# Attention's product with V's low part in 64-row tiles of TensorE

## The chip, the cores and the metric

The kernel runs on one core of a Trainium2 chip. The metric is the device time of one execution in microseconds (us), as the median of several executions. The engines are PE (TensorE's products, with its weight loads as PEld), DVE (VectorE), ACT (ScalarE), POOL (GpSimd) and SP (SyncE, which issues the DMAs).

## The reference

One decoder layer over 32 batches of 64 tokens with 512 features, all in float32: self-attention with 32 query heads in 8 groups, cross attention over a context, and a feed-forward part with signed weights and routed scales. After each of the three comes a residual sum and a layer norm. The change touches the self-attention alone:

```python
q = (x @ Wq).reshape(B, T, H, D).transpose(0, 2, 1, 3)
k = (x @ Wk).reshape(B, T, G, D).transpose(0, 2, 1, 3)
v = (x @ Wv).reshape(B, T, G, D).transpose(0, 2, 1, 3)
q = _apply_rope(q, cos, sin)
k = _apply_rope(k, cos, sin)
qg = q.reshape(B, G, rep, T, D)
scores = jnp.einsum('bgrtd,bgsd->bgrts', qg, k) * D ** (-0.5)
scores = jnp.where(causal, scores, -jnp.inf)
probs = jax.nn.softmax(scores, axis=-1)
out = jnp.einsum('bgrts,bgsd->bgrtd', probs, v)
out = out.reshape(B, H, T, D).transpose(0, 2, 1, 3).reshape(B, T, H * D)
return out @ Wo + bo
```

Here T is 64, D is 128, H is 32, G is 8 and rep is 4.

## The kernel before

The large products are made in a shorter float format (fp32r) from split operands: a number is its high part, rounded to fp32r, plus a low part, the rest. A product of two numbers is then high by high, high by low and low by high.

The first part of the kernel, self-attention, is 32 iterations of one loop: 8 groups of heads (g), and for each 4 chunks (c) of 512 tokens, which is 8 batches, or 4 pairs of batches (r). Iteration n = 4g + c. In an iteration each engine has a written order of instructions, tied to the other engines' by semaphores:

- PE projects K, four Q and V of chunk n (`project`, 12 products of 512 columns each; tile j is K for j = 0, a Q head for j = 1 to 4, V for j = 5). Between tiles 3 and 4 it transposes the probabilities of the chunk before (`turn_probs`). After V it makes the products of probabilities and V for the chunk before (`attention_b`, which calls `mix` for each pair r), transposes V (L426), makes the scores of chunk n (`score`, L383) and projects the attention's output for the chunk before (`out_project`, L369 to L371).
- ACT copies halves of K and Q for the rotation (`swap`, which writes `swapped`), the high part of the transposed probabilities (`turn_high`, which writes `pt`), V (`v_turn`, `v_high`), the high part of the mixed output (`mixed_high`, which writes `o_high`) and makes the exponentials.
- DVE multiplies by the cosine (`times_cos`, which writes `by_cos`), makes the low parts (`turn_low`, `mixed_low`, `values_low`, all through one helper whose line is L832), the rest of the softmax (`shift`, `sums`, `normalise_probs`) and the residual sums (`add`). `shift` ends with two subtractions (L897) whose inputs both lie in SBUF.
- POOL finishes the rotation (`rotate`: by the sine, L1206, and the sum, L1214, which writes `k_rot` or `q_rot`). At the last chunk of a group (c = 3) it also makes six low parts of the next group's weights (`split_w_low`, L1194), and DVE makes the high parts between its `times_cos`.

`score` waits for all five rotated tiles of its iteration. `out_project` for pair r waits for the low part `o_low` of that pair, and from r = 2 on for the residual sum of pair r - 2, which frees its bank of PSUM.

For a pair r of batches, `pt` has 128 rows: the 64 source positions of a batch twice, once as the high part of the transposed probabilities and once as the low part. In batch b the high part stands in rows 64b to 64b + 63, the low part in the others. `v_high` holds V's high part in both halves of the rows, so that one product adds both parts of the probabilities. `v_low` holds V's low part in rows 64b to 64b + 63 and zeros in the others, set once at the start, so that a product over 128 rows gives V's low part by the probabilities' high part.

After the 32 iterations `finish` runs the last chunk's attention with the first products of the second part (cross attention and feed-forward, over 16 tiles of 128 tokens), which follows.

## Time and profile before

| | before |
|---|---|
| median of 3 executions | 1266.17 us (1265.28 to 1268.17) |
| the profiled execution's own time | 1269.57 us |
| its span in the trace | 1267.8 us |
| PE busy | 1209.8 us (95%) |
| PE weight loads | 1013.0 us (80%) |
| DVE busy | 847.9 us (67%) |
| ACT busy | 565.0 us (45%) |
| POOL busy | 652.8 us (51%) |
| busy share of PE, 500 to 800 us | 299.83 of 300.00 us |

The times of all rows come from the profiled execution, whose clock starts at the first instruction; 1.77 us of its own time lie outside the span. The ends of products in the trace are modelled, so that a product of 512 columns is shown with 0.39 us while the next one starts 0.23 us after it: what counts for PE is the distance between starts.

### The profile page before, as it was taken

What the parts mean: (1) busy time and instruction counts of PE and PEld (TensorE: products, weight loads), DVE (VectorE), ACT (ScalarE), POOL (GpSimd) and SP (SyncE); (2) the same over time, 40 slices, a digit from 0 to 9 for tenths busy, and PEclk for the clock granted to TensorE, in tenths of its full rate; (3) what the DMA queues carried; (4) which work ended last, traced back from release to release, by engine and by line L of the source; (5) the groups of instructions that cost most, each with busy time, mean ns of one, the idle gap of its engine ahead of it and who ended that gap; (6) DMA issues with size and microseconds to landing.
All of it is one profiled execution on the core that took longest, in us unless ns stands there. A gap on an engine that the chain in (4) does not pass through costs nothing.

```text
span 1267.8 us, 24797 instructions
## 1 busy us (share of the span) xinstructions
PE 1209.8 (95%) x9952; PEld 1013.0 (80%) x9952; DVE 847.9 (67%) x1405; ACT 565.0 (45%) x994; POOL 652.8 (51%) x626
## 2 busy tenths in 40 slices
PE   7899999999999999999999999999999999688885
PEld 6688888888888888888888888888888887576664
DVE  6666765666567655766566657665666558799973
ACT  4444444444444444444444444444444444355542
POOL 5855844364436443645464546454555432367764
PEclk9999999999999999999999999999999999899986
DMA  6100110001000010001000100010000002111110
GB/s 229 53 2 1 39 51 1 1 34 38 14 1 34 1 51 1 26 10 50 1 1 34 51 1 1 34 51 1 1 34 1 1 1 72 36 36 53 60 36 34
DMA packets 12930, 37.20 MB, mean 29 GB/s; under 512 B 2784, under 2 KB 3424, under 8 KB 10896
## 3 DMA queue, kind: packets, MB, share of 16 engines
q1 hardware_dynamic: 12816, 35.61, 8.1%
q8 instruction: 80, 1.31, 0.4%
q14 instruction: 34, 0.28, 0.1%
HBM read 31.41 MB, written 4.19 MB: 28 GB/s over the span
## 4 chain that ended last, share of the span: by engine, by line
PE 80%; DVE 11%; issue 4%; POOL 3%; ACT 1%; DMA 0%; DVEq 0%; SPq 0%; POOLq 0%; ACTq 0%
PE ps L335 14%; PE ps L337 14%; PE ps L336 14%; PE ps L369 9%; PE ps L371 8%; PE ps L370 8%; PE ps L383 5%; PE ps L359 2%; PE ps L360 2%; PE ps L346 2%; DVE prob L897 1%; DVE stats L946 1%; PE ps L426 1%; DVE xsum L1008 1%; POOL rstd L1261 1%
## 5 line engine op out<-in xcount | busy, mean ns | idle before, releaser
L1206 POOL TENSOR_TENSOR swapped<-swapped,const 128x512 f32<-128x512 f32 x160 | 207.1, 1295 | 347.9 <-ACT swapped L642 344.1
L642 ACT ACTIVATE swapped<-ps 64x512 f32<-64x512 f32 x320 | 189.8, 593 | 384.0 <-PE ps L337 381.4
L335 PE MATMUL ps<-x_high,w_high 128*128 128x512 f32 x768 | 304.1, 396 | 4.3 <-DVE by_cos L877 2.3
L336 PE MATMUL ps<-x_low,w_high 128*128 128x512 f32 x768 | 300.7, 392 | 0.0
L337 PE MATMUL ps<-x_high,w_low 128*128 128x512 f32 x768 | 300.7, 392 | 0.0
L877 DVE TENSOR_TENSOR by_cos<-ps,const 128x512 f32<-128x512 f32 x160 | 110.7, 692 | 249.8 <-ACT swapped L642 186.0
L369 PE MATMUL ps<-wo_high,o_high 128*128 128x512 f32 x512 | 204.2, 399 | 0.4
L371 PE MATMUL ps<-wo_high,o_low 128*128 128x512 f32 x512 | 199.8, 390 | 0.0
L370 PE MATMUL ps<-wo_low,o_high 128*128 128x512 f32 x512 | 199.6, 390 | 0.0
L1214 POOL TENSOR_TENSOR q_rot<-by_cos,swapped 128x512 f32<-128x512 f32 x128 | 167.8, 1311 | 11.7 <-DVE by_cos L877 2.3
L335 PEld LDWEIGHTS ps<-x_high,w_high 128*128 128x128 f32 x768 | 145.2, 189 | 34.2 <-DVE by_cos L877 2.8
L337 PEld LDWEIGHTS ps<-x_high,w_low 128*128 128x128 f32 x768 | 145.1, 189 | 30.3
L336 PEld LDWEIGHTS ps<-x_low,w_high 128*128 128x128 f32 x768 | 145.4, 189 | 28.9
L642 ACT ACTIVATE o_high<-ps 128x512 fp32r<-128x512 f32 x128 | 72.8, 598 | 112.1 <-PE ps L371 111.7
L369 PEld LDWEIGHTS ps<-wo_high,o_high 128*128 128x128 f32 x512 | 96.2, 188 | 24.5 <-DVE o_low L832 3.4
L371 PEld LDWEIGHTS ps<-wo_high,o_low 128*128 128x128 f32 x512 | 96.1, 188 | 20.5
L832 DVE TENSOR_TENSOR o_low<-ps,o_high 128x512 fp32r<-128x512 f32 x128 | 85.3, 687 | 40.6 <-ACT o_high L642 40.6
L370 PEld LDWEIGHTS ps<-wo_low,o_high 128*128 128x128 f32 x512 | 96.3, 188 | 18.7
L941 DVE TENSOR_TENSOR resid<-ps,resid 128x512 f32<-128x512 f32 x128 | 87.3, 686 | 22.7 <-PE ps L371 21.4
L832 DVE TENSOR_TENSOR pt<-ps,pt 64x512 fp32r<-64x512 f32 x128 | 88.1, 688 | 15.4 <-ACT pt L642 13.3
L642 ACT ACTIVATE v_high<-ps 64x512 fp32r<-64x512 f32 x128 | 75.7, 592 | 26.3 <-PE ps L426 25.2
L1194 POOL TENSOR_TENSOR w_low<-stage,w_high 128x512 fp32r<-128x512 f32 x48 | 64.2, 1365 | 44.7 <-DVE w_high L840 33.5
(107 smaller groups left out, 1756.5 us busy)
## 6 DMA issues: line engine op xcount, KB each, us to landing
stage<-in_wqkv SPq DMA_DIRECT2D x7, 1536.0 KB, 6.6
stage<-in_wo SPq DMA_DIRECT2D x8, 1024.0 KB, 4.9
ctx_t<-in_ctx SPq DMA_DIRECT2D x16, 256.0 KB, 2.8
out<-final SPq DMA_DIRECT2D x16, 256.0 KB, 2.4
resid<-in_x SPq DMA_DIRECT2D x3, 1024.0 KB, 12.7
stage<-in_wqkv SPq DMA_DIRECT2D x1, 1280.0 KB, 8.5
resid<-in_x SPq DMA_DIRECT2D x4, 256.0 KB, 4.2
raw_w<-in_f_w SPq DMA_DIRECT2D x1, 1024.0 KB
```

Source lines behind the costliest of these rows:

```text
L335: mm(acc, w_high[:, k, cols], x_high[:, k, tok], start=(k == 0), stop=False)
L336: mm(acc, w_high[:, k, cols], x_low[:, k, tok], start=False, stop=False)
L337: last = mm(acc, w_low[:, k, cols], x_high[:, k, tok], start=False, stop=(k == KT - 1))
L369: mm(acc, o_high[:, r % 2, h, :], wo_high[:, h, :], start=(h == 0), stop=False)
L370: mm(acc, o_high[:, r % 2, h, :], wo_low[:, h, :], start=False, stop=False)
L371: last = mm(acc, o_low[:, r % 2, h, :], wo_high[:, h, :], start=False, stop=(h == REP - 1))
L642: return nc.scalar.activation(dst, src, ACT.Copy)
L832: return v.tensor_tensor(dst, src, high, ALU.subtract)
L877: v.tensor_tensor(by_cos[:, slot, :].rearrange("p (b t) -> p b t", t=T), ps[:, bank, :].rearrange("p (b t) -> p b t", t=T), cos.unsqueeze( ...
L941: v.tensor_tensor(tile, ps[:, BANK_ACC + r % 2, :], tile, ALU.add).then_inc(resid_added, 1)
L1206: gp.tensor_tensor(part, part, sin.unsqueeze(1).to_broadcast([P, 8, T]), ALU.mult)\
L1214: gp.tensor_tensor(dst, by_cos[:, slot, :].rearrange("p (b t) -> p b t", t=T), part, ALU.add).then_inc(rotated, 1)
```

## The change

The product with `v_low` is made over 64 rows in place of 128. `mix` becomes `mix_high`, which makes the product with `v_high` over 128 rows as before, and `mix_low`, which makes the products with `v_low` for two pairs r at once: that of the even pair from rows 0 to 63, that of the odd pair from rows 64 to 127, one after the other in the program and into different banks of PSUM. `mix_low` stands behind the transposes of V in the loop.

So that the operands stand in these rows, the probabilities' high part is now in rows 0 to 63 for even pairs and in rows 64 to 127 for odd ones, whatever the batch b; `v_low` is written in the same halves and its zeros are no longer needed (the memset and its semaphore go). `turn_high` on ACT and `turn_low` on DVE wrote two pairs with one instruction; as the halves now differ between an even and an odd pair, each makes two instructions of 256 columns in place of one of 512. The same holds for `values_low` on DVE. Since two accumulations in one bank are open at once, only the first product in a bank clears it.

```diff
+        def high_rows(q):
+
+            return slice(q * T, (q + 1) * T)
...
-            def mix(m, r):
-
-                bank = (BANK_ACC, BANK_ACC + 1, BANK_TURN, BANK_TURN + 1)[r]
+            def mix_bank(r):
+                return ps[:, (BANK_ACC, BANK_ACC + 1, BANK_TURN, BANK_TURN + 1)[r], :]
+
+            def mix_high(m, r):
+
                 pe.wait_ge(pt_low_done, 2 * m + r // 2 + 1)
+                for b in range(2):
+                    mm(mix_bank(r)[:, b * 2 * P:(b + 1) * 2 * P], v_high[:, r, b, :], pt[:, r, b, :],
+                       start=(b == 0), stop=False, skip_group_check=True)
+
+            def mix_low(m, h):
+
 
                 pe.wait_ge(v_low_done, m + 1)
                 for b in range(2):
-                    acc = ps[:, bank, b * 2 * P:(b + 1) * 2 * P]
-                    mm(acc, v_high[:, r, b, :], pt[:, r, b, :], start=True, stop=False)
-                    last = mm(acc, v_low[:, r, b, :], pt[:, r, b, :], start=False, stop=True)
-                last.then_inc(mixed, 1)
+                    for q in range(2):
+                        r = 2 * h + q
+                        last = mm(mix_bank(r)[:, b * 2 * P:(b + 1) * 2 * P], v_low[high_rows(q), r, b, :],
+                                  pt[high_rows(q), r, b, :], start=False, stop=True, skip_group_check=True)
+                        if b == 1:
+                            last.then_inc(mixed, 1)
...
                 for r in range(PAIRS):
-                    mix(m, r)
+                    mix_high(m, r)
...
                 last.then_inc(v_turned, 1)
+                if not first:
+                    mix_low(m, 0)
+                    mix_low(m, 1)
                 if first:
                     pe.wait_ge(x_low_done, TILES)
                 score(n, first)
...
                 attention_b(m)
+                mix_low(m, 0)
+                mix_low(m, 1)
                 project_v(1)
...
                         rows = slice(b * T, (b + 1) * T)
-                        last = copy(pt[rows, 2 * h:2 * h + 2, b, :],
-                                    ps[rows, BANK_TURN + h, :].rearrange("p (q j) -> p q j", q=2))
+                        for q in range(2):
+                            last = copy(pt[high_rows(q), 2 * h + q, b, :], ps[rows, BANK_TURN + h, q * 2 * P:(q + 1) * 2 * P])
...
-            v.memset(v_low[:, :, :, :].bitcast(F32), 0.0).then_inc(zeroed, 1)
...
-                        rows, others = slice(b * T, (b + 1) * T), slice((1 - b) * T, (2 - b) * T)
-                        last = low(pt[others, 2 * h:2 * h + 2, b, :],
-                                   ps[rows, BANK_TURN + h, :].rearrange("p (q j) -> p q j", q=2),
-                                   pt[rows, 2 * h:2 * h + 2, b, :].bitcast(F32))
+                        rows = slice(b * T, (b + 1) * T)
+                        for q in range(2):
+                            last = low(pt[high_rows(1 - q), 2 * h + q, b, :],
+                                       ps[rows, BANK_TURN + h, q * 2 * P:(q + 1) * 2 * P],
+                                       pt[high_rows(q), 2 * h + q, b, :].bitcast(F32))
...
                 for b in range(2):
                     rows = slice(b * T, (b + 1) * T)
-                    last = low(v_low[rows, :, b, :], ps[rows, BANK_PROJ, :].rearrange("p (r d) -> p r d", r=PAIRS),
-                               v_high[rows, :, b, :].bitcast(F32))
+                    turned = ps[rows, BANK_PROJ, :].rearrange("p (h q d) -> p h q d", h=2, q=2)
+                    high = v_high[rows, :, b, :].bitcast(F32).rearrange("p (h q) d -> p h q d", q=2)
+                    for q in range(2):
+                        dst = v_low[high_rows(q), :, b, :].rearrange("p (h q) d -> p h q d", q=2)
+                        last = low(dst[:, :, q, :], turned[:, :, q, :], high[:, :, q, :])
```

On PE, the place between V's projection and the output's is this before, in iteration 1 (L359 and L360 alternate, 8 times each, and the last two of these 16 rows stand here; L426 are the transposes of V, L383 the scores, L369 begins the output's projection):

```order
L359 MATMUL ps<-pt,v_high 128x256
L360 MATMUL ps<-pt,v_low 128x256
L426 MATMUL ps<-const,v_turn 128x128 x4
L383 MATMUL ps<-k_rot,q_rot 64x64 x32
L369 MATMUL ps<-wo_high,o_high 128x512
```

In the changed kernel the same place reads so, whole (lines have new numbers: L362 is the product with `v_high`, L372 that with `v_low`, L440 the transposes, L397 the scores, L383 the output's projection):

```order
L341 MATMUL ps<-x_high,w_low 128x512
L362 MATMUL ps<-pt,v_high 128x256 x8
L440 MATMUL ps<-const,v_turn 128x128 x4
L372 MATMUL ps<-pt,v_low 128x256 x8
L397 MATMUL ps<-k_rot,q_rot 64x64 x32
L383 MATMUL ps<-wo_high,o_high 128x512
```

The eight products with `v_low` are still eight instructions of 256 columns, but of 64 rows each, and they have moved from between the others to a place between the transposes and the scores.

On DVE, from the residual sums of one iteration to the scores' mask of the next, before:

```order
L832 TENSOR_TENSOR v_low<-ps,v_high 64x4x128 x2
L941 TENSOR_TENSOR resid<-ps,resid 128x512
L832 TENSOR_TENSOR o_low<-ps,o_high 128x2x4x64
L905 TENSOR_REDUCE row_sum<-prob 128x8 x2
L909 RECIPROCAL row_inv<-row_sum 128x8 x2
L915 TENSOR_TENSOR prob<-prob,row_inv 128x512 x2
L941 TENSOR_TENSOR resid<-ps,resid 128x512 x2
L877 TENSOR_TENSOR by_cos<-ps,const 128x512 x4
L832 TENSOR_TENSOR pt<-ps,pt 64x2x256 x4
L877 TENSOR_TENSOR by_cos<-ps,const 128x512
L832 TENSOR_TENSOR o_low<-ps,o_high 128x2x4x64 x2
L887 TENSOR_TENSOR prob<-ps,const 128x512 x2
```

And in the changed kernel:

```order
L850 TENSOR_TENSOR v_low<-ps,v_high 64x2x128 x4
L960 TENSOR_TENSOR resid<-ps,resid 128x512
L850 TENSOR_TENSOR o_low<-ps,o_high 128x2x4x64
L923 TENSOR_REDUCE row_sum<-prob 128x8 x2
L927 RECIPROCAL row_inv<-row_sum 128x8 x2
L933 TENSOR_TENSOR prob<-prob,row_inv 128x512 x2
L960 TENSOR_TENSOR resid<-ps,resid 128x512 x2
L895 TENSOR_TENSOR by_cos<-ps,const 128x512 x4
L850 TENSOR_TENSOR pt<-ps,pt 64x256 x8
L895 TENSOR_TENSOR by_cos<-ps,const 128x512
L850 TENSOR_TENSOR o_low<-ps,o_high 128x2x4x64 x2
L905 TENSOR_TENSOR prob<-ps,const 128x512 x2
```

The order is the same; the rows that write `v_low` and `pt` have twice as many instructions of half the width. ACT is changed in the same way at `pt`, which stands between the fourth and the fifth pair of its copies for the rotation:

```order
L661 ACTIVATE swapped<-ps 64x512 x8
L661 ACTIVATE pt<-ps 64x256 x8
L661 ACTIVATE swapped<-ps 64x512 x2
L661 ACTIVATE v_turn<-ps 128x512
L661 ACTIVATE o_high<-ps 128x2x4x64 x2
```

In place of the second row there were four instructions, `L642 ACTIVATE pt<-ps 64x2x256 x4`.

## Rows read from the trace of the kernel before

**Rows 1.** The page's chain that ended last: share of the span by engine.

```profile
PE 80%; DVE 11%; issue 4%; POOL 3%; ACT 1%; DMA 0%; DVEq 0%; SPq 0%; POOLq 0%; ACTq 0%
```

**Rows 2.** Timeline of PE, iteration 16: start, length (us), engine, line, instruction, count.

```profile
553.80 0.28 PE L359 MATMUL ps<-pt,v_high 128*128 128x256 f32 x1
...
555.71 0.60 PE L426 MATMUL ps<-const,v_turn 128*128 128x128 f32 x4
556.24 2.09 PE L383 MATMUL ps<-k_rot,q_rot 128*64 128x64 f32 x64
558.25 0.50 PE L369 MATMUL ps<-wo_high,o_high 128*128 128x512 f32 x1
```

**Rows 3.** Timelines of ACT, DVE and POOL over the same iteration.

```profile
548.89 2.42 ACT L642 ACTIVATE pt<-ps 64x512 fp32r<-64x512 f32 x4
551.33 1.20 ACT L642 ACTIVATE swapped<-ps 64x512 f32<-64x512 f32 x2
...
550.12 2.81 DVE L832 TENSOR_TENSOR pt<-ps,pt 64x512 fp32r<-64x512 f32 x4 [0.53 <-ACT pt L642]
552.96 0.69 DVE L877 TENSOR_TENSOR by_cos<-ps,const 128x512 f32<-128x512 f32 x1
...
560.16 1.28 DVE L897 TENSOR_TENSOR prob<-prob,row_max 128x512 f32<-128x512 f32 x2
...
553.97 1.30 POOL L1214 TENSOR_TENSOR q_rot<-by_cos,swapped 128x512 f32<-128x512 f32 x1
```

**Rows 4.** Groups by line and timeline of PE: products in 64x64 tiles of the second part.

```profile
L457 PE MATMUL ps<-ctx_t,blocks 64*64 64x256 f32 x128 | 11.4, 428 | 0.0
...
1150.15 0.61 PE L457 MATMUL ps<-ctx_t,blocks 64*64 64x256 f32 x8
```

**Rows 5.** Groups by line, shapes apart: ACT and DVE at several widths.

```profile
L642 ACT ACTIVATE pt<-ps 64x512 fp32r<-64x512 f32 x128 | 76.0, 594 | 6.1 <-PE ps L346 3.8
...
L642 ACT ACTIVATE routing_turn<-ps 96x128 fp32r<-96x128 f32 x16 | 4.1, 258 | 4.4 <-PE ps L560 4.4
...
L832 DVE TENSOR_TENSOR pt<-ps,pt 64x512 fp32r<-64x512 f32 x128 | 88.1, 688 | 15.4 <-ACT pt L642 13.3
...
L1023 DVE TENSOR_REDUCE r_max<-ps 128x1 f32<-128x8 f32 x16 | 2.2, 137 | 3.2 <-PE ps L552 3.2
```

**Rows 6.** Timelines of PE, DVE and POOL over iteration 15, the last of a group.

```profile
523.21 2.09 PE L383 MATMUL ps<-k_rot,q_rot 128*64 128x64 f32 x64
...
531.01 0.50 PE L369 MATMUL ps<-wo_high,o_high 128*128 128x512 f32 x1
...
533.87 0.39 PE L369 MATMUL ps<-wo_high,o_high 128*128 128x512 f32 x1
...
520.36 0.69 DVE L877 TENSOR_TENSOR by_cos<-ps,const 128x512 f32<-128x512 f32 x1
...
527.13 2.63 DVE L897 TENSOR_TENSOR prob<-prob,row_max 128x512 f32<-128x512 f32 x2
...
530.88 1.38 DVE L832 TENSOR_TENSOR v_low<-ps,v_high 64x512 fp32r<-64x512 f32 x2
...
532.90 0.68 DVE L832 TENSOR_TENSOR o_low<-ps,o_high 128x512 fp32r<-128x512 f32 x1
...
521.20 1.35 POOL L1214 TENSOR_TENSOR q_rot<-by_cos,swapped 128x512 f32<-128x512 f32 x1 [0.32 <-DVE by_cos L877]
522.50 6.71 POOL L1194 TENSOR_TENSOR w_low<-stage,w_high 128x512 fp32r<-128x512 f32 x5
```

**Rows 7.** Timelines of PE and DVE after the last iteration.

```profile
1065.44 0.39 PE L359 MATMUL ps<-pt,v_high 128*128 128x256 f32 x1 [0.19 <-DVE pt L832]
...
1067.17 0.50 PE L369 MATMUL ps<-wo_high,o_high 128*128 128x512 f32 x1
...
1062.57 2.81 DVE L832 TENSOR_TENSOR pt<-ps,pt 64x512 fp32r<-64x512 f32 x4 [0.55 <-ACT pt L642]
```

**Rows 8.** Groups of PE by line: the first product of each projection, and its waits.

```profile
L335 PE MATMUL ps<-x_high,w_high 128*128 128x512 f32 x768 | 304.1, 396 | 4.3 <-DVE by_cos L877 2.3 <-DVE x_low L832 1.4 <-DVE v_low L832 0.5
```

More of the change, by code:

```diff
@@ L166, in decoder_layer @@
         x_turned, x_high_done, x_low_done = sem("x_turned"), sem("x_high_done"), sem("x_low_done")
-        zeroed, biased = sem("zeroed"), sem("biased")
+        biased = sem("biased")
         w_high_done, w_low_done = sem("w_high_done"), sem("w_low_done")
@@ L1061, in sign_tile, with values_low @@
                 v.tensor_tensor(sign_w[:, k, :], raw_w[:, k, :], below[:, :], ALU.subtract).then_inc(sign_step, 1)
-            def values_low(n, first):
+            def values_low(n):
                 dve.wait_ge(v_high_done, n + 1)
-                if first:
-                    dve.wait_ge(zeroed, 1)
                 for b in range(2):
                     rows = slice(b * T, (b + 1) * T)
-                    last = low(v_low[rows, :, b, :], ps[rows, BANK_PROJ, :].rearrange("p (r d) -> p r d", r=PAIRS),
-                               v_high[rows, :, b, :].bitcast(F32))
+                    turned = ps[rows, BANK_PROJ, :].rearrange("p (h q d) -> p h q d", h=2, q=2)
[3 more added lines that the diff above has]
+                        last = low(dst[:, :, q, :], turned[:, :, q, :], high[:, :, q, :])
                 last.then_inc(v_low_done, 1)
@@ L1105, in iteration @@
                 if first:
-                    values_low(n, first)
+                    values_low(n)
                 shift(n)
@@ L1112, in iteration @@
                     mixed_low(m, 2)
-                    values_low(n, first)
+                    values_low(n)
                 if not first:
```

## The prediction

> **What bounds the kernel.** I read the chain that ended last first: PE holds 80% of it and issue 4% [rows 1]. Then the timeline of one iteration in the middle. In iteration 16 PE begins the 16 products of probabilities and V at 553.80 us, the transposes of V at 555.71, the scores at 556.24 and the output's projection at 558.25 [rows 2], and none of these rows shows idle time. So the first part is bound by what PE streams, and a product taken off PE is worth its distance to the next one, as long as nothing that PE waits for comes later than PE itself. The 16 products take 555.71 - 553.80 = 1.91 us, 0.12 each: those with V's low part hold PE for 8 x 0.12 = 0.96 us in each of 31 iterations.
>
> Next I read what stands close behind PE. The scores wait for the fifth rotated tile. It is made by a chain over three engines [rows 3]: ACT copies the probabilities' high part (four instructions, 2.42 us from 548.89) and only then the halves of tile 4 (from 551.33 to 552.53); DVE makes the probabilities' low part (2.81 us from 550.12) and only then tile 4's product with the cosine (552.96 to 553.65); POOL adds (553.97 to 555.27). The scores begin at 556.24, so this chain has 0.97 us of slack, and the change lengthens the instructions at its head while it shortens PE's way to the scores.
>
> **PE's side of the change.** Removed: the 0.96 us of full-height products. Added: the same eight as four pairs. I take a pair as one, 0.12 us, so 0.48 in all. No row of the first part shows 64-row tiles in fp32r. The nearest are the 64x64 tiles of the second part: eight products of 256 columns lie within 0.61 us where one is shown with 0.43 [rows 4], so the seven others add 0.18 us together, where eight one after the other at 0.12 each would add 0.84. Bounds for the four pairs: 0.48 (both tiles at once) and 0.96 (in turn). I choose the lower, since tiles that differ only in their rows do run at once in rows 4.
>
> Moved: the pairs now stand between transposes (128 rows) and scores (64 columns), so there is one more change of tile shape. Its price has two parts. From the transposes' start to the scores there are 0.53 us, while four transposes at (0.60 - 0.27) / 3 = 0.11, with 0.27 for the last alone, need 0.44: 0.09 us for draining. The first product after a change of shape is shown with 0.50 us [rows 2] where one in the stream has 0.39 [rows 6]: 0.11 us for a weight load that is not hidden. I take 0.20; it could be 0.09 (drain alone). The Trainium skill, "TensorEngine Tiling (Array Packing)", section Key Properties, says that a change of tiling mode, unlike a change of tile within a mode, drains TensorE: a rule that speaks against this change. "TensorE: Matmul & The Clock Gate", step 4 (drain), puts a drain at about 128 cycles, as an estimate 0.05 us; the trace shows more.
>
> So PE itself could reach the scores 0.96 - 0.48 - 0.20 = 0.28 us earlier, at 555.96.
>
> **The cost on ACT and DVE.** An ACT copy takes 594 ns at 512 columns and 258 at 128 [rows 5]; on that line one of 256 takes about 370. Four of 512 take 2.42 us, so there are 15 ns between them, and eight of 256 take 8 x 0.385 = 3.07 us: 0.65 more. On DVE 64x512 takes 688 ns, and the reduction of 8 columns from PSUM 137 [rows 5]: 1.09 ns per column, about 410 at 256 columns. With the 19 ns between instructions that 2.81 us for four show, eight take 8 x 0.43 = 3.44 us: 0.63 more. Bounds: no fixed cost at all, then nothing is added; nothing saved by the smaller width, then 2.4 us and 2.8 us are added. The 258 and the 137 ns are rows of their own engines and close to the middle, so I keep my values. `values_low` becomes four of 0.43, 1.72 in place of 1.38 us: 0.34 more.
>
> **An iteration without weights to split (24 of 31).** DVE's first half waits for ACT's first half, four copies of 0.385 in place of two of 0.6, 0.33 us later. So tile 4's cosine product ends 0.33 + 0.63 = 0.96 later, at 554.61. POOL starts 0.15 after it (521.05 to 521.20 in [rows 6]) at 554.76, ends at 556.06, and PE follows 0.06 later (DVE's end at 1065.38 to 1065.44 in [rows 7]): scores at 556.12, not at 555.96. Of the 0.28 us, 0.16 become a wait for `q_rot`, and 0.12 are left. V's transposes also wait for this cosine product and would start at 553.80 + 0.96 = 554.76, which hides it. 24 x 0.12 = 2.9 us gained. The output's low parts come about 1.3 us later than before since PE finishes the mix later, but `out_project` starts only at 558.1; this is hidden.
>
> **An iteration that splits weights (7: c = 3 of groups 0 to 6).** Here DVE begins the low parts late anyway, and only 0.63 us count. The cosine product ends at 521.05 + 0.63 = 521.68, POOL's sum runs from 521.83 to 523.18, the scores start at 523.24: nothing gained, where they started at 523.21 [rows 6]. Behind the sum POOL has five `split_w_low` queued, 6.71 us from 522.50, and these now start 0.63 later. DVE's two subtractions of `shift` start at 527.13 and take 2.63 us, while in iteration 16, where POOL is free, they take 1.28 [rows 3, 6]: they end only after POOL's fifth at 529.21. With POOL 0.63 later they end 0.63 later, and behind them on DVE are a residual sum and the low part that PE's third `out_project` waits for; it starts at 531.01 now (PE stands there a little already) and would start at 531.64. Then `values_low`, 0.34 longer, meets a slack of 533.87 - 533.58 - 0.06 = 0.23 before the fourth `out_project` [rows 6]: 0.11 more. Per iteration 0.63 + 0.11 = 0.74, in seven 5.2 us lost.
>
> **The ends.** After the last iteration PE waits for the low parts (it starts the second half at 1065.44, right after DVE's 1065.38 [rows 7]). DVE's end moves by 0.33 + 0.63 to 1066.34; PE then makes four high products (0.48), changes shape (0.20), makes the second pair (begins 0.12 later, result 0.28 later); ACT's copy and DVE's low part take 0.60 and 0.69 with 0.05 before each, and 0.06 to PE: 1068.94 in place of 1067.17, 1.8 us lost. In iteration 0 PE waits 0.5 us in all for `v_low` [rows 8]: 0.3 more. The memset at the start goes, in the shade of the first DMAs: nothing.
>
> **Sum.** -2.9 + 5.2 + 1.8 + 0.3 = +4.4 us. The profiled execution took 1269.57 us (span 1267.8 and 1.8 around it), 3.4 over the median of the runs; I carry the sum to the median: 1266.2 + 4.4 = 1270.6 us.
>
> **Rivals.**
> - PE's gain comes through (the other side). If 256 columns cost little more than half of 512, the chain to `q_rot` keeps its slack. It decides below 0.97 - 0.28 - 0.06 = 0.63 us of delay for `q_rot` (I expect 0.79). At no delay PE gains 0.28 in 31 iterations, 8.7 us: 1257.5; near the threshold, with part of the losses, 1263. For it: the prices at 256 columns are interpolated. Against: both engines' short instructions show a fixed part of 140 to 170 ns. By the skill's drain of 0.05 us, above, this case would give 31 x 0.43 = 13.3 us: 1253.
> - The tiles run in turn. Then the four pairs take 0.96 us and PE reaches the scores at 556.44, 0.20 later than before: 24 x 0.20 = 4.8 lost in place of 2.9 gained, 5.2 + 1.8 + 0.5 + 0.3 as above: +12.6, 1278.8. For it: rows 4 are products that give their columns at a slower rate. Against: rows 4. The skill's "TensorE: Matmul & The Clock Gate", Part 3, reports 3.07 times the speed for four row tiles at 512 columns, which would make the pairs as an estimate some 0.15 us longer in all and leave the sum as it is; no run here shows it yet.
> - The collision moves away. If DVE's subtractions get in before POOL's fourth or fifth `split_w_low`, the seven iterations cost 0.03 each: -2.9 + 0.2 + 2.1 = -0.6, 1265.6. For it: the order is settled by a few tenths of a us. Against: POOL's instructions stand back to back over DVE's whole stretch. The skill, "SBUF - State Buffer", section on who interferes with whom, says that a VectorE operation with two inputs in SBUF and a GpSimd one exclude each other, and that the one that starts first holds the ports; the 2.63 against 1.28 us agree.
>
> **How the numbers follow.** Chances: forecast 0.57 (its own range 1267.5 to 1274), gain comes through 0.18 (1256 to 1263.5), in turn 0.12 (1276 to 1282), collision gone 0.13 (1264 to 1267.5). A measurement here tells some 0.2%, 2.5 us, from no change. Faster by more: 0.18 and a little of the last, 0.20. Within: most of the last and the low edge of the forecast, 0.16. Slower: 0.64. The range from 1260.5 to 1278 leaves out most of the first rival and half of the second.
>
> **What would show it.** Right: `v_low` products in pairs of starts a few ns apart, four pairs in about 0.48 us; an idle time before the scores put down to `q_rot` in most iterations; distances between iterations of about 32.57 where they were 32.69, and some 0.7 more than before in seven of them, with a longer wait at the third `out_project`; ACT's copies near 370 ns, DVE's near 410. Wrong: scores without a wait, pairs 0.12 us apart within themselves, or no longer subtractions beside POOL. The forecast fails most easily in the seven iterations: they carry 5.2 of the 4.4 us.

## The result, and the profile after

The changed kernel takes 1275.38 us (median of 4, 1274.78 to 1276.43) where the kernel before takes 1266.81 us (median of 4, 1265.28 to 1268.17): a ratio of 1.0069, 95% interval 1.0051 to 1.0086, 8.6 us slower. The profiled execution took 1274.78 us with a span of 1273.0 us.

The page of the changed kernel: busy time of each engine with its share and its instructions, and the chain that ended last. The chain answers to [rows 1].

```profile
PE 1204.8 (95%) x9952; PEld 996.6 (78%) x9952; DVE 875.1 (69%) x1596; ACT 585.3 (46%) x1122; POOL 652.7 (51%) x626
...
PE 62%; DVE 20%; issue 7%; POOL 5%; ACT 4%; DMA 1%; SPq 0%; DVEq 0%; POOLq 0%; ACTq 0%
```

PE is 5.0 us less busy than before, DVE 27.2 and ACT 20.3 us more, with 191 and 128 more instructions, and the span is 5.2 us longer. PE's share of the chain fell from 80% to 62%: the chain now leaves PE in places where it used to stay on it.

The timelines of iteration 16, PE first, then ACT, DVE and POOL. They answer to [rows 2] and [rows 3].

```profile
554.96 1.11 PE L362 MATMUL ps<-pt,v_high 128*128 128x256 f32 x8
555.91 0.64 PE L440 MATMUL ps<-const,v_turn 128*128 128x128 f32 x4
556.48 0.74 PE L372 MATMUL ps<-pt,v_low 64*128 64x256 f32 x8
557.32 2.08 PE L397 MATMUL ps<-k_rot,q_rot 128*64 128x64 f32 x64
559.33 0.50 PE L383 MATMUL ps<-wo_high,o_high 128*128 128x512 f32 x1
...
550.05 3.12 ACT L661 ACTIVATE pt<-ps 64x256 fp32r<-64x256 f32 x8
553.20 1.20 ACT L661 ACTIVATE swapped<-ps 64x512 f32<-64x512 f32 x2
...
551.63 3.49 DVE L850 TENSOR_TENSOR pt<-ps,pt 64x256 fp32r<-64x256 f32 x8 [0.88 <-ACT pt L661]
555.15 0.69 DVE L895 TENSOR_TENSOR by_cos<-ps,const 128x512 f32<-128x512 f32 x1
...
561.24 1.28 DVE L915 TENSOR_TENSOR prob<-prob,row_max 128x512 f32<-128x512 f32 x2
...
555.98 1.28 POOL L1234 TENSOR_TENSOR q_rot<-by_cos,swapped 128x512 f32<-128x512 f32 x1 [0.22 <-DVE by_cos L895]
```

The way from the first product of the mix to the scores is 557.32 - 554.96 = 2.36 us; in [rows 2] it was 2.44. The eight low products, which alternate between the two halves of the array's rows, have starts at 1.525 and 1.528 us after the mix's first start, then 1.748 and 1.752, 1.865 and 1.868, 1.983 and 1.987: pairs 3 to 4 ns apart, 0.22 us from the first to the second and 0.12 from there on. ACT's eight copies take 3.12 us, DVE's eight low parts 3.49. Tile 4's cosine product ends at 555.84, POOL starts 0.14 later, ends at 557.26, and the scores start 0.06 after that. The row of the scores shows no idle time, because the modelled length of the low products (0.74 us) runs to 557.22; that they wait is seen from POOL's end, and from the experiment that takes the wait away.

Iteration 15, which splits weights: PE, DVE and POOL. The rows answer to [rows 6].

```profile
523.49 2.09 PE L397 MATMUL ps<-k_rot,q_rot 128*64 128x64 f32 x64
...
531.93 0.50 PE L383 MATMUL ps<-wo_high,o_high 128*128 128x512 f32 x1 [0.68 <-DVE o_low L850]
...
534.89 0.50 PE L383 MATMUL ps<-wo_high,o_high 128*128 128x512 f32 x1
...
537.75 0.39 PE L339 MATMUL ps<-x_high,w_high 128*128 128x512 f32 x1
...
521.28 0.69 DVE L895 TENSOR_TENSOR by_cos<-ps,const 128x512 f32<-128x512 f32 x1
...
527.42 3.26 DVE L915 TENSOR_TENSOR prob<-prob,row_max 128x512 f32<-128x512 f32 x2
...
531.20 0.67 DVE L850 TENSOR_TENSOR o_low<-ps,o_high 128x512 fp32r<-128x512 f32 x1
531.80 1.72 DVE L850 TENSOR_TENSOR v_low<-ps,v_high 64x256 fp32r<-64x256 f32 x4
...
522.12 1.32 POOL L1234 TENSOR_TENSOR q_rot<-by_cos,swapped 128x512 f32<-128x512 f32 x1 [0.31 <-DVE by_cos L895]
523.40 6.73 POOL L1214 TENSOR_TENSOR w_low<-stage,w_high 128x512 fp32r<-128x512 f32 x5
```

DVE's two subtractions take 3.26 us, POOL's fifth `split_w_low` ends at 530.13, and the third `out_project` waits 0.68 us for DVE's low part. The row of PE's waits over the whole span (us in all, times, longest) shows that the same happens seven times:

```profile
PE ps L383 <- DVE o_low L850: 4.8, 7, 0.7
```

After the last iteration: PE's timeline, which answers to [rows 7].

```profile
1067.97 1.06 PE L362 MATMUL ps<-pt,v_high 128*128 128x256 f32 x4 [2.11 <-DVE pt L850]
1069.64 1.22 PE L362 MATMUL ps<-pt,v_high 128*128 128x256 f32 x4 [0.61 <-DVE pt L850]
1070.79 1.22 PE L372 MATMUL ps<-pt,v_low 64*128 64x256 f32 x8
...
1073.00 0.79 PE L383 MATMUL ps<-wo_high,o_high 128*128 128x512 f32 x1
```

The same stretch in windows (length, busy time of PE, PEld, DVE, ACT, POOL with instructions, granted clock of TensorE, DMA share, GB/s):

```profile
1066.00:1068.00 2.00, 0.03 (x1) 0.06 (x1) 1.90 (x6) 1.92 (x6) 0.00 (x0) 1.00 0.49 123
1068.00:1070.00 2.00, 1.39 (x5) 1.09 (x6) 1.93 (x5) 0.29 (x1) 0.00 (x0) 0.53 0.02 8
1070.00:1072.00 2.00, 2.00 (x16) 1.55 (x15) 0.31 (x1) 0.38 (x1) 0.00 (x0) 0.50 0.00 0
1072.00:1074.00 2.00, 2.00 (x12) 1.08 (x11) 1.75 (x3) 0.71 (x2) 0.00 (x0) 0.50 0.00 0
1074.00:1076.00 2.00, 2.00 (x8) 1.61 (x7) 1.66 (x5) 0.00 (x0) 1.48 (x3) 0.76 0.00 0
1076.00:1078.00 2.00, 2.00 (x10) 1.65 (x10) 0.91 (x2) 1.55 (x3) 1.84 (x3) 1.00 0.01 4
```

PE waits 2.11 and then 0.61 us for probabilities, and from about 1068.2 to 1075 us the granted clock stands at half (1.2 of 2.4 GHz): four high products are shown with 1.22 us where four before them, begun at full speed, have 1.06, and a projection's first product with 0.79 where 0.50 is usual. In the kernel before the clock stayed at 1.00 over this stretch, of which one window:

```profile
1066.00:1068.00 2.00, 2.00 (x18) 1.34 (x17) 1.97 (x5) 0.00 (x0) 0.00 (x0) 1.00 0.03 8
```

**Where the time went.** I measure the loop by the distance from the first product of one iteration's projection to that of the next, and the end by the distance from iteration 31's first product to the first product of the cross attention's scores, which follow `out_project`. "Others" are the iterations that split no weights.

| kernel | others, us | splitting, us | end, us |
|---|---|---|---|
| before | 32.69 | 33.05 | 51.18 |
| changed | 32.62 | 33.96 | 54.75 |

23 of the others (iteration 0 has no mix) give 23 x 0.07 = 1.6 us back, the seven splitting ones cost 7 x 0.91 = 6.4, the end 3.6: +8.4 us, where 8.6 were measured.

### The profile page after: what moved, and what is told of

It reads as the page before. It is cut to its first block, busy times and chain, and to the rows that moved or that the text cites. A ratio compares the mean times of both kernels' runs of the same rounds, so it can differ in the third digit from the quotient of the medians.

```text
span 1273.0 us, 25018 instructions
## 1 busy us (share of the span) xinstructions
PE 1204.8 (95%) x9952; PEld 996.6 (78%) x9952; DVE 875.1 (69%) x1596; ACT 585.3 (46%) x1122; POOL 652.7 (51%) x626
## 4 chain that ended last, share of the span: by engine, by line
PE 62%; DVE 20%; issue 7%; POOL 5%; ACT 4%; DMA 1%; SPq 0%; DVEq 0%; POOLq 0%; ACTq 0%
PE ps L341 10%; PE ps L339 10%; PE ps L340 10%; PE ps L383 9%; PE ps L385 8%; PE ps L384 8%; DVE pt L850 6%; PE ps L397 4%; ACT pt L661 3%; POOL q_rot L1234 2%; DVE prob L915 2%; DVE by_cos L895 1%; DVE stats L965 1%; DVE o_low L850 1%; DVE prob L905 1%
## 5 line engine op out<-in xcount | busy, mean ns | idle before, releaser
L383 PE MATMUL ps<-wo_high,o_high 128*128 128x512 f32 x512 | 205.7, 402 | 4.8 <-DVE o_low L850 4.8
L850 DVE TENSOR_TENSOR pt<-ps,pt 64x256 fp32r<-64x256 f32 x256 | 108.1, 422 | 25.0 <-ACT pt L661 21.2
L383 PEld LDWEIGHTS ps<-wo_high,o_high 128*128 128x128 f32 x512 | 96.2, 188 | 32.3 <-DVE o_low L850 11.5
L661 ACT ACTIVATE pt<-ps 64x256 fp32r<-64x256 f32 x256 | 96.9, 379 | 8.1 <-issue 4.4
```

Of the source, the lines that this page charges most:

```text
L383: mm(acc, o_high[:, r % 2, h, :], wo_high[:, h, :], start=(h == 0), stop=False)
L661: return nc.scalar.activation(dst, src, ACT.Copy)
L850: return v.tensor_tensor(dst, src, high, ALU.subtract)
```

## The experiments

Lines in the rows of variants shift by one to a few against the changed kernel, since the variants differ in length; the code's names tell them apart.

**The kernel before once more.** No edit.

> The kernel before once more, for a second profile of it. In the first profile the stretch from iteration 0 to iteration 2 (starts 10.81 to 77.53 us) held 2.5 us more than that of the changed kernel (10.72 to 75.56), although the change adds work there. Theory: an accident of that one execution, which is 3 us above the median of its kernel; here iteration 2 starts near 74.5 us and the span is near 1264 us. Rival: the stretch is always so long in the kernel before, iteration 2 starts at 77.5 us and the span is near 1268 us; then the changed kernel gains something at the start that I have not seen.

Measured: 1268.86 us in one execution, span 1266.9; distances 32.69 and 33.05, end 51.17. The loop and the end repeat to 0.01 us. What varies from execution to execution is the start: iteration 2 begins at 77.53 us in the execution of [rows 2] and at 75.78 here, between the 74.5 expected and the 77.5 of the rival, so neither is shown; over all traces it lies between 74.6 and 78.1 us. The windows of both at that place (columns as above) differ in the granted clock, 0.72 against 1.00:

```profile
48.00:54.00 6.00, 5.50 (x17) 4.37 (x18) 5.39 (x8) 1.77 (x4) 5.21 (x4) 0.72 0.00 0
```

```profile
48.00:54.00 6.00, 5.60 (x25) 4.59 (x26) 5.47 (x9) 2.02 (x4) 5.84 (x5) 1.00 0.00 0
```

So single spans are compared from iteration 2 on, and verdicts come from the medians.

**The copies alone, halves side by side.** The kernel before, with each copy of `turn_high`, `turn_low` and `values_low` cut in two, but rows and places as before. Both halves of the same rows follow each other.

```diff
                     for b in range(2):
                         rows = slice(b * T, (b + 1) * T)
-                        last = copy(pt[rows, 2 * h:2 * h + 2, b, :],
-                                    ps[rows, BANK_TURN + h, :].rearrange("p (q j) -> p q j", q=2))
+                        for q in range(2):
+                            last = copy(pt[rows, 2 * h + q, b, :],
+                                        ps[rows, BANK_TURN + h, q * 2 * P:(q + 1) * 2 * P])
```

> The kernel before, with only the copies halved: turn_high, turn_low and values_low in instructions of 64x256 at the old places, products of V as before. Theory: q_rot comes 0.8 us later, which the 0.97 us of slack hide in 24 iterations (distance stays 32.69 us); the seven that split weights go from 33.04 to about 33.9 us (POOL's low parts of the weights later, DVE's subtractions of shift behind them, the third out_project 0.6 to 0.7 us later, the fourth 0.1 more, 0.1 for a weight load that is not hidden): 6.2 us; the end 1 us, the start 0.3: 7.5 us slower, about 1274 us. Rival (the tiles cost it): within 1 us of before.

Measured: 1272.21 us, ratio 1.0018 (1.0005 to 1.003); distances 32.69 and 33.38. The sign was right and the size wrong: 33.9 was expected in the splitting iterations. ACT's and DVE's rows in iteration 15 say why:

```profile
514.00 2.65 ACT L642 ACTIVATE pt<-ps 64x256 fp32r<-64x256 f32 x8
...
515.67 3.09 DVE L833 TENSOR_TENSOR pt<-ps,pt 64x256 fp32r<-64x256 f32 x8
...
525.26 2.93 DVE L898 TENSOR_TENSOR prob<-prob,row_max 128x512 f32<-128x512 f32 x2
```

One instruction still takes 373 ns on ACT and 418 on DVE, but eight take 2.65 and 3.09 us, not 8 x 0.373 = 2.98 and 8 x 0.418 = 3.34: two in a row that read the same rows and write the same rows start 0.28 us apart on ACT and 0.34 on DVE, so they overlap by 0.10 and 0.08 us. In the changed kernel the rows that are written change with every instruction, and the starts are 0.39 and 0.43 us apart. Hence the next one. The time itself is known less well than its distances: in the twelve executions, eight with a mean granted clock of 0.976 took 1270.95 to 1273.87 us and four at 0.981 to 0.982 took 1267.53 to 1269.01, and the trace is of one of the four.

**The copies alone, rows alternating.** The same edit with the loops over q and b exchanged, in all three places:

```diff
-                    for b in range(2):
-                        rows = slice(b * T, (b + 1) * T)
-                        last = copy(pt[rows, 2 * h:2 * h + 2, b, :],
-                                    ps[rows, BANK_TURN + h, :].rearrange("p (q j) -> p q j", q=2))
+                    for q in range(2):
+                        for b in range(2):
+                            rows = slice(b * T, (b + 1) * T)
+                            last = copy(pt[rows, 2 * h + q, b, :],
+                                        ps[rows, BANK_TURN + h, q * 2 * P:(q + 1) * 2 * P])
```

> e2_halved_copies with the eight instructions of turn_high and turn_low in another order, so that each one works on other rows than the one ahead of it, as in the changed kernel. In e2_halved_copies eight of DVE took 3.09 us and eight of ACT 2.65, in the changed kernel 3.49 and 3.12. Theory: instructions on the same rows overlap a little, and those on other rows don't; here 3.49 and 3.12 us again, q_rot later by 0.8 us, the seven distances at 33.8 to 33.96 in place of 33.38 us, 3 to 4 us slower than e2_halved_copies and about 7 us slower than before (1.005). Rival (the copies are slower in the changed kernel because they read and write at different rows): 3.09 and 2.65 us as in e2_halved_copies, and the same time as there.

Measured: 1276.20 us, ratio 1.0061 (1.0046 to 1.0076); distances 32.69 and 33.96, end 52.20. The rows of ACT and DVE:

```profile
517.05 3.13 ACT L642 ACTIVATE pt<-ps 64x256 fp32r<-64x256 f32 x8
...
518.72 3.49 DVE L833 TENSOR_TENSOR pt<-ps,pt 64x256 fp32r<-64x256 f32 x8
...
528.39 3.25 DVE L898 TENSOR_TENSOR prob<-prob,row_max 128x512 f32<-128x512 f32 x2
```

3.13, 3.49 and 3.25 us are the changed kernel's 3.12, 3.49 and 3.26. The copies alone, without any tile, give the whole 0.91 us of the splitting iterations and nearly the whole of the slowdown. They cost nothing in the others, where the chain to `q_rot` had 0.97 us of slack.

**The tiles alone.** The changed kernel with V's batches in another order, so that each copy keeps its 512 columns. What decides which half of a bank holds which batch is `score_columns`; `v_turn` and the transposes of V follow it.

```diff
         def score_columns(b, j):
-            return (b // 2) * 4 + 2 * j + b % 2
+            return (2 * (b // 4) + b % 2) * 4 + 2 * j + b // 2 % 2
...
-                    for b in range(2):
-                        rows = slice(b * T, (b + 1) * T)
-                        for q in range(2):
-                            last = copy(pt[high_rows(q), 2 * h + q, b, :], ps[rows, BANK_TURN + h, q * 2 * P:(q + 1) * 2 * P])
+                    for q in range(2):
+                        last = copy(pt[high_rows(q), 2 * h + q, :, :],
+                                    ps[high_rows(q), BANK_TURN + h, :].rearrange("p (b j) -> p b j", b=2))
```

> The changed kernel's 64-row tiles on TensorE, without its halved copies. The scores' columns and V's columns are put in another order, so that the transposes already bring the two batches of an even pair into rows 0 to 63 and those of an odd pair into rows 64 to 127; turn_high, turn_low and values_low are then four, four and two instructions of 512 columns, as in the kernel before. Theory (the halved copies cost the time): PE reaches the scores 0.24 us earlier in 24 iterations, the seven that split weights stay as they are because their wait for DVE absorbs the gain, the end loses 0.7 us: 5 us faster than before, about 1262 us, no wait for q_rot. Rival (the tiles and their place behind the transposes cost the time: changes of shape, the mixed output later): as slow as the changed kernel, about 1275 us, the seven iterations at 33.96 us.

Measured: 1262.38 us, ratio 0.9952 (0.9938 to 0.9966); distances 32.42 and 33.04, end 52.93. PE's timeline of iteration 16, and the row of its waits at the third `out_project`:

```profile
548.51 1.11 PE L362 MATMUL ps<-pt,v_high 128*128 128x256 f32 x8
549.46 0.62 PE L440 MATMUL ps<-const,v_turn 128*128 128x128 f32 x4
550.01 0.74 PE L372 MATMUL ps<-pt,v_low 64*128 64x256 f32 x8
550.68 2.09 PE L397 MATMUL ps<-k_rot,q_rot 128*64 128x64 f32 x64
...
PE ps L383 <- DVE o_low L849: 2.4, 7, 0.3
```

From the low products to the scores there are 0.67 us, in the changed kernel 0.84: 0.17 us is what `q_rot` costs there. The mix reaches the scores after 2.17 us in place of 2.44, so the tiles are worth 0.27 us per iteration. In the splitting iterations they gain nothing: the third `out_project` waits for the same low part as before, 0.3 us longer.

**Only the rows of even pairs.** The same kernel without the low products of the odd pairs; its output lacks V's low part there.

```diff
                 for b in range(2):
-                    for q in range(2):
+                    for q in range(1):
...
-                            last.then_inc(mixed, 1)
+                            last.then_inc(mixed, 2)
```

> e1_regrouped without the low products of the odd pairs (rows 64 to 127): four low products per iteration are left, all at rows 0 to 63; the output lacks V's low part in the odd pairs. In e3_rows_in_turn the same four even products were followed by the four odd ones and the distances were those of e1_regrouped, 32.42 us. Theory (products at the same rows run in turn, 0.12 us apart, and the queue starts those at other rows beside them although they stand four places behind): here the four start 0.12 us apart and the distance is still 32.42 us, as the odd ones cost nothing. Rival (two products of 64 rows take half the time of one of 128, whatever their rows): four take 0.24 us and the distance falls to 32.2 us.

**The rows in turn.** The same kernel, with all four low products of even pairs ahead of the four of odd pairs:

```diff
-                for b in range(2):
-                    for q in range(2):
-                        r = 2 * h + q
-                        last = mm(...)
+                for q in range(2):
+                    for h in range(2):
+                        for b in range(2):
+                            r = 2 * h + q
+                            last = mm(...)
+                last.then_inc(mixed, 4)
```

> e1_regrouped with the eight products of V's low part in another order: first the four of the even pairs (rows 0 to 63), then the four of the odd pairs (rows 64 to 127). If tiles at different rows run at once and those at the same rows in turn, the eight take 7 to 8 times 0.12 us in place of 4 times: 0.36 to 0.48 us more per iteration, so PE reaches the scores 0.1 to 0.2 us later than in the kernel before: 24 x 0.4 = 9.6 us over e1_regrouped, about 1271 us. If the order were of no matter, it would be equal to e1_regrouped.

Measured: even rows only, 1266.43 us in one execution, distances 32.43 and 33.07; rows in turn, 1265.26 us, ratio 0.9973 (0.9959 to 0.9986), distances 32.42 and 33.06. The low products and the scores in PE's timelines, first of even rows only, then of the rows in turn:

```profile
552.82 0.74 PE L372 MATMUL ps<-pt,v_low 64*128 64x256 f32 x4
553.49 2.08 PE L397 MATMUL ps<-k_rot,q_rot 128*64 128x64 f32 x64
```

```profile
552.63 0.75 PE L372 MATMUL ps<-pt,v_low 64*128 64x256 f32 x8
553.31 2.08 PE L396 MATMUL ps<-k_rot,q_rot 128*64 128x64 f32 x64
```

Four products of the same rows take as long (0.67 us) as eight of both (0.68): a pair does cost what one costs. My expectation of the rows in turn was that turns would take pairs apart and cost 9.6 us. They did not: the starts in the trace are again two at a time (552.632 and 552.645, 552.855 and 552.868, 552.974 and 552.986, 553.091 and 553.105), although even rows alone are 0.12 us apart (1.724, 1.842 and 1.967 us after the mix's start). Eight in strict turn would need 8 x 0.12 = 0.96 us. So products of the other rows run beside products that stand four places ahead of them. The Trainium skill, "TensorE: Matmul & The Clock Gate", Part 3, states that products keep the program's order in start and end, without reordering; 0.68 us for eight in this order disagrees with the start part of it. Which record belongs to which rows the trace doesn't say, so the reading rests on that distance.

**Place and shape.** The kernel before, with its full-height low products moved to the place of the change (behind V's transposes), and the tiles alone with the low products ahead of the transposes. The first edit is shown against the changed kernel's `mix_low`; copies, zeros and places of the probabilities are those of the kernel before:

```diff
                 for b in range(2):
                     for q in range(2):
                         r = 2 * h + q
-                        last = mm(mix_bank(r)[:, b * 2 * P:(b + 1) * 2 * P], v_low[high_rows(q), r, b, :],
-                                  pt[high_rows(q), r, b, :], start=False, stop=True, skip_group_check=True)
+                        last = mm(mix_bank(r)[:, b * 2 * P:(b + 1) * 2 * P], v_low[:, r, b, :],
+                                  pt[:, r, b, :], start=False, stop=True, skip_group_check=True)
```

> The kernel before with only the order on TensorE changed: the eight high products, V's transposes, then the eight low products over all 128 rows with the zeros. It shows what the place alone does. Theory: no change of tile shape is added and no product is saved, the scores start at the same time as before and the distances stay at 32.69 and 33.05 us; the output's low parts come later but are hidden in the loop; the end loses about 1 us: ratio 1.001. Rival (the later mix delays out_project or DVE's mask): distances over 32.8 us.

```diff
                 if not first:
                     attention_b(m)
+                    mix_low(m, 0)
+                    mix_low(m, 1)
...
                 last.then_inc(v_turned, 1)
-                if not first:
-                    mix_low(m, 0)
-                    mix_low(m, 1)
```

> e1_regrouped with the low products in 64-row tiles right behind the high ones, ahead of V's transposes. It has one change of tile shape more (64 rows back to 128 for the transposes, then to the scores' columns). I price a change at 0.09 us of draining and 0.11 us for the first weight load: the distance grows from 32.42 by 0.1 to 0.2 us, to 32.5 to 32.6 us, 3 to 6 us over e1_regrouped, and the end is better by 1 us since the output's parts are ready earlier. Rival: changes of shape cost nothing when the next weights are not waited for, the distance stays at 32.42 us.

Measured: full height moved, 1270.77 us, ratio 1.0006 (0.9993 to 1.002), distances 32.69 and 33.05; tiles first, 1265.62 us, ratio 0.9974 (0.9954 to 0.9994), distances 32.53 and 33.03. PE's timeline of tiles first:

```profile
551.16 0.74 PE L372 MATMUL ps<-pt,v_low 64*128 64x256 f32 x8
551.83 0.66 PE L442 MATMUL ps<-const,v_turn 128*128 128x128 f32 x4
552.41 2.09 PE L397 MATMUL ps<-k_rot,q_rot 128*64 128x64 f32 x64
```

Moving costs nothing in the loop. Ahead of the transposes the tiles stand between two full-height groups, so there is one change of shape more than behind them, and the distance is 32.53 - 32.42 = 0.11 us longer.

**The collision taken away.** The changed kernel, in which POOL begins its six `split_w_low` only when DVE's subtractions are done:

```diff
                 if c == CHUNKS - 1 and not last_group:
+                    pool.wait_ge(shifted, 2 * (n + 1))
                     for j in range(PROJ_TILES):
                         split_w_low(g + 1, j)
```

> The changed kernel, with one wait more on POOL: split_w_low of the last chunk of a group starts only after DVE's two subtractions of shift. Theory (in those seven iterations DVE's subtractions wait for POOL's low parts, and the change makes POOL late): the subtractions take 1.3 us in place of 3.3, the third out_project no longer waits, the seven distances fall from 33.96 to 32.6 us: 7 x 1.34 = 9.4 us faster than the changed kernel, about 1266 us on the scale of its 1275, so near the kernel before. Rival (something else is late in these iterations, such as the high parts of the weights on DVE or values_low): the seven stay over 33.5 us and the total over 1272 us.

The same line in the kernel before:

> The kernel before with the wait on POOL alone. Theory: the seven distances fall from 33.05 to 32.69 us, 2.5 us faster than before, ratio 0.998. It is also the fair base for e5_regrouped_pool_waits: what the tiles are worth once the collision is gone.

The same line with the tiles alone, and with the last iteration's low products of a half right behind its high ones:

> e1_regrouped (64-row tiles without halved copies) with the same wait on POOL, and in finish the low products of the first two pairs before the high ones of the last two. Theory: the seven iterations fall from 33.04 to 32.42 us, 4.3 us; the end gains about 1.1 us (the first out_project 40.3 us after the last iteration's start becomes 39.2): about 5.4 us faster than e1_regrouped, ratio to the kernel before about 0.991. Rival: with the seven collisions gone, another wait of the same size shows up behind them (POOL's low parts now late for the next group's first projection), and the total equals that of e1_regrouped, 0.995.

Measured: changed kernel with the wait, 1266.67 us, ratio 0.9986 (0.9972 to 1.0), distances 32.62 and 32.74; before with the wait, 1266.95 us, 0.9986 (0.9976 to 0.9997), 32.69 and 32.69; tiles alone with the wait, 1257.87 us, 0.9912 (0.9898 to 0.9927), 32.42 and 32.42. DVE and POOL in iteration 15 of the changed kernel with the wait:

```profile
523.80 1.28 DVE L915 TENSOR_TENSOR prob<-prob,row_max 128x512 f32<-128x512 f32 x2
...
525.16 7.74 POOL L1214 TENSOR_TENSOR w_low<-stage,w_high 128x512 fp32r<-128x512 f32 x6 [5.34 <-DVE prob L915]
```

The subtractions are back at 1.28 us and the extra 1.22 us of a splitting iteration (33.96 - 32.74) is gone. What stays, 32.74 - 32.62 = 0.12 us, lies ahead of the scores: in iteration 15 they start at 519.87 us, 2.48 after the mix at 517.39, where iteration 16 of the changed kernel has 2.36, since tile 4's cosine product ends 0.96 us after the mix's start there, in place of 0.88, and POOL's sum takes 1.32 us in place of 1.28. With the tiles alone nothing stays. The last kernel beats both: 0.9912 against 0.9986 for the fair base that has the same wait.

**All together.** Distances as above; the sum is 23 times the difference of the first, 7 times that of the second, and that of the end; beside it what the ratio gives.

| kernel | others | splitting | end | sum | measured |
|---|---|---|---|---|---|
| changed | 32.62 | 33.96 | 54.75 | +8.4 | +8.6 |
| copies, rows alternating | 32.69 | 33.96 | 52.20 | +7.4 | +7.7 |
| copies, side by side | 32.69 | 33.38 | 51.56 | +2.7 | +2.3 |
| full height moved | 32.69 | 33.05 | 53.13 | +2.0 | +0.8 |
| before, POOL waits | 32.69 | 32.69 | 52.68 | -1.0 | -1.8 |
| changed, POOL waits | 32.62 | 32.74 | 53.88 | -1.1 | -1.8 |
| rows in turn | 32.42 | 33.06 | 54.86 | -2.4 | -3.4 |
| tiles first | 32.53 | 33.03 | 52.00 | -3.0 | -3.3 |
| tiles alone | 32.42 | 33.04 | 52.93 | -4.5 | -6.1 |
| tiles alone, POOL waits | 32.42 | 32.42 | 52.69 | -9.1 | -11.2 |

Even rows only ran once and is left out. The sums are 2.1 us off at most. They come from one execution each, the part behind the end varies between 185.9 and 189.6 us over all kernels without a pattern that I could tie to an edit, and the clock at the end differs between executions (below).

## Why the prediction came out as it did

**The number.** +4.4 us were worked out and 8.6 measured. 1275.38 us lies above the forecast's own range (1267.5 to 1274) and inside the wider one (1260.5 to 1278). Three terms missed in the same direction: -2.9 became -1.6, +5.2 became +6.4 and +1.8 became +3.6. The time alone is nearer to the rival of tiles in turn (1278.8) than to the forecast (1270.6); what decides between them are the pairs of starts and the kernel with the tiles alone.

**PE's side: right.** 0.28 us per iteration was worked out and 0.27 measured (32.69 to 32.42 with the tiles alone). The pairs run at once, 0.12 us each. The price of the change of shape, 0.20 us, is inside it: 0.96 - 0.48 - 0.27 = 0.21. The drain that the Trainium skill's "TensorE: Matmul & The Clock Gate", step 4, suggests, as an estimate 0.05 us, would have given 0.43.

**The halved copies: right, in part by luck.** 3.07 and 3.44 us were worked out, 3.12 and 3.49 measured; `values_low` 1.72 and 1.72. The same number of instructions with rows side by side costs 2.65 and 3.09 us (1.51 for `values_low`). I had taken the gap between instructions from four copies that alternate too, so my price was that of alternating rows without my knowing that there is another.

**The other iterations: right mechanism, too large a gain.** Scores late by `q_rot`: 0.12 us of gain expected, 0.07 measured (32.62), and 23 distances carry it, not 24: that of iteration 31 is part of the end. Against the mix's start the cosine product ends 1.03 us later (0.88 us after it, 555.84 - 554.96, in place of 0.15 before it, [rows 2, 3]), where 0.96 were worked out: each group of eight was 0.05 us longer than priced.

**The splitting iterations: right mechanism, too small a size.** 0.74 us expected, 0.91 measured, 6.4 in place of 5.2 us. The third `out_project` starts 28.14 us after the iteration's first product, 0.68 later than the 27.46 of before (0.63 expected), and the fourth 0.10 us after that (0.11 expected). Not priced were 0.13 us behind that: the fourth starts after a stall now, with its weight load in the open (0.50 us shown in place of 0.39 in [rows 6], and 0.34 us to the next start where 0.23 is usual). That the collision carries the loss is shown by the wait on POOL, which takes it away in each kernel, and that the copies bring it about by the kernel that has them alone. The Trainium skill, "SBUF — State Buffer", section Who interferes with whom, says that a DVE instruction with two SBUF inputs contends with a GpSimd instruction that reads SBUF. The traces agree: 3.26 us beside POOL, 1.28 without it.

**The end: half of it.** 1.8 us expected, 3.6 measured. What the argument covered came: the copies alone cost 1.0 (52.20 in place of 51.18), where 0.33 + 0.63 = 0.96 were worked out, and tiles first, with whole copies and at full clock, 0.8 (52.00), which is the rest of the 1.8. These add up to 1.8 only if the two effects are independent, which no single kernel shows. The other 1.8 us come on top in the changed kernel, where the granted clock falls to half after a wait of 2.11 us and stays there for some 7 us. I put them down to the clock; they are a remainder, not a measurement. The clock was not in the prediction, and its rows of before gave no sign, since they stand at 1.00. The fall shows at this place in eight of the thirteen traces: in the changed kernel, rows in turn and even rows only it lasts 6 to 7 us (ends of 54.75, 54.86 and 54.32), in five others 3 to 4 us (52.68 to 53.88); in both of the kernel before, in both of copies alone and in tiles first there is none (51.18, 51.17, 51.56, 52.20, 52.00). Length of the fall and length of the end go together. One comparison gives its price without another edit in between: the kernel before and the same with POOL's wait have the same code behind iteration 31, and PE waits 1.31 and 0.19 us in both. The first has no fall and an end of 51.18, the second has one of 3 to 4 us and an end of 52.68: 1.5 us. The windows from 3 to 4 us after the mix's start, of the kernel before and of before with the wait:

```profile
1067.07:1068.07 1.00, 1.00 (x8) 0.76 (x5) 0.97 (x4) 0.00 (x0) 0.00 (x0) 1.00 0.00 0
```

```profile
1065.13:1066.13 1.00, 1.00 (x9) 0.31 (x8) 0.96 (x4) 0.00 (x0) 0.00 (x0) 0.50 0.00 0
```

What starts the fall stays open: the waits of these two are equal, and PE waited 1.36 and 0.62 us both in full height moved, which has it, and in tiles first, which has not. Of executions without a trace only the mean granted clock is known, not where it fell; that of the copies side by side differs within one kernel (0.976 against 0.981) and the time with it, by some 4 us.

**The start: not to be seen.** 0.3 us expected. Iteration 2 begins at 75.56 us, and at 75.78 in the second execution of the kernel before, but at 74.6 to 78.1 over all traces, far more than 0.3.

**The rivals.** That PE's gain comes through falls with the 32.62: `q_rot` was late enough to eat most. That the tiles run in turn falls with the pairs, and with 0.9952 for the tiles alone. That the collision moves away falls with 3.26 us and the seven waits.

## What to carry to other kernels

An edit that takes work off the bounding engine pays by what its helpers need for it: here PE gained 0.27 us per iteration, and four more copies on ACT with six more low parts on DVE cost 0.9 in seven iterations. Arrange the data so that the copies keep their width: the same tiles then are worth 0.48%. And look before the edit for two other engines that hold each other up: 0.6 us of delay mattered most where it fell on POOL's stretch of weight splitting, and the wait that ends the collision is worth 0.14% alone and 0.40% with the tiles (0.9952 to 0.9912, which holds a small change of the last half's order too).

## What the runs showed of the hardware that I had not expected

- ACT and DVE overlap consecutive instructions by 0.10 and 0.08 us where both read the same 64 rows and write the same 64 rows: eight of 256 columns take 2.65 and 3.09 us. With the rows alternating they take 3.13 and 3.49, at the same 0.37 to 0.42 us for one.
- PE runs a product of the other 64 rows beside one that stands four places ahead of it in the program: eight in 0.68 us, in either order.
- One more change of tile shape in the stream costs 0.11 us per iteration (32.53 against 32.42).
- Behind the waits at the end of the loop TensorE's granted clock stood at 0.50 for 3 to 7 us, in eight traces and not in five. With the same code and the same waits a fall of 3 to 4 us came with an end 1.5 us longer (52.68 against 51.18).
